# Attention output kept in feature order, softmax sums inverted on compact rows and multiplied in the projection

## What was changed

The transposes and the normalising leave attention. ScalarE's copy, still unnormalised and in feature order, is stored as rows of `attnT`, and the row of sums to `sums`. Per head the sums are loaded as 128 x 16, inverted on VectorE, and stored to `recips`. In the projection a block is loaded in feature order in 3 transfers, and 22 more spread each head's reciprocals over its feature rows; VectorE multiplies the two, ScalarE's high part and VectorE's low part are then made from SBUF. The 20 transposes of a block ahead of the projection go. The inner loops of the projection are unrolled. In the MLP the order of the first loads changes, the loads of w1's low part follow each other one at a time, and TensorE's start waits for the zeroed pads alone, not for the basis' low part.

```diff
-OUT_AT = {1: 1, 5: 0}
...
-            def store(n):
-                sp.wait_ge(ob_ready, (n + 1) * NQB)
-                dst = g["attn_scratch"][(n // H) * T:(n // H + 1) * T, (n % H) * HD:(n % H + 1) * HD].rearrange("(t p) d -> p t d", p=P)
-                sp.dma_start(dst, ob[n % 2][:, :, :]).then_inc(out_st[n % 2], 16)
+            def store(n, qb):
+                sp.wait_ge(oT_ready, n * NQB + qb + 1)
+                for x in range(2):
+                    cols = slice(qb * QB + x * 512, qb * QB + (x + 1) * 512)
+                    sp.dma_start(g["attnT"][n * HD:(n + 1) * HD, cols], oT[qb][x * VW:x * VW + HD, :]).then_inc(out_st[qb], 16)
+                    sp.dma_start(g["sums"][n:n + 1, cols], oT[qb][x * VW + HD:x * VW + HD + 1, :]).then_inc(out_st[qb], 16)
+
+            def load_sums(n):
+
+                for qb in range(NQB):
+                    sp.wait_ge(out_st[qb], 64 * (n + 1))
+                if n > 1:
+                    sp.wait_ge(recips_out, 16 * (n - 1))
+                sp.dma_start(sums[:, n % 2, :], g["sums"][n].rearrange("(p j) -> p j", p=P)).then_inc(sums_in, 16)
+
+            def store_recips(n):
+                sp.wait_ge(recips_ready, n + 1)
+                sp.dma_start(g["recips"][n].rearrange("(p j) -> p j", p=P), recips[:, n % 2, :]).then_inc(recips_out, 16)
...
-            store(NH - 1)
-            for u in range(2):
-                sp.wait_ge(out_st[u], 16 * NH // 2)
+            store(NH - 1, 1)
+            load_sums(NH - 1)
+            store_recips(NH - 1)
+            sp.wait_ge(recips_out, 16 * NH)
...
-            def out_half(n, qb, bk):
-                pe.wait_ge(oT_ready, n * NQB + qb + 1)
-                for t in range(4):
-                    last = pe.transpose(bk[:, t * P:(t + 1) * P], oT[qb][:, t * P:(t + 1) * P], ident[:, :])
-                last.then_inc(use_done, 1)
...
-            def normalise(n, qb, bk):
...
+            def reciprocals(n):
+                dve.wait_ge(sums_in, 16 * (n + 1))
+                if n > 1:
+                    dve.wait_ge(recips_out, 16 * (n - 1))
+                dve.reciprocal(recips[:, n % 2, :], sums[:, n % 2, :]).then_inc(recips_ready, 1)
...
+def head_rows():
+
+    cuts = sorted(set(range(0, D, HD)) | set(range(0, D, P)) | {D})
+    once = [(f // P, f % P, f % P + e - f, f // HD) for f, e in zip(cuts, cuts[1:])]
+    return once + [(c, p0 + rows(c), p1 + rows(c), h) for c, p0, p1, h in once if c == KC - 1]
+
+
+HEAD_ROWS = head_rows()
+IN_PARTS = 3 + len(HEAD_ROWS)
...
             def load_attention(it):
-                src = av[bass.ds(it, 1)].rearrange("a p t d -> p (a t) d")
-                sp.dma_start(oi[:, :, 0:D], src).then_inc(s["o_in"], 16)
-                sp.dma_start(oi[:, :, D:KC * P], src[:, :, full * P:D]).then_inc(s["o_in"], 16)
+
+                r0, cols = it // BPB * D, slice(it % BPB * BLK, it % BPB * BLK + BLK)
+                sp.dma_start(oi[:, 0:full, :], g["attnT"][r0:r0 + full * P, cols].rearrange("(c p) n -> p c n", p=P)).then_inc(s["o_in"], 16)
+                for p0 in (0, tail):
+                    sp.dma_start(oi[p0:p0 + tail, full, :], g["attnT"][r0 + full * P:r0 + D, cols]).then_inc(s["o_in"], 16)
+                for c, p0, p1, h in HEAD_ROWS:
+                    of = g["recips"][it // BPB * H + h:it // BPB * H + h + 1, cols]
+                    sp.dma_start(rb[p0:p1, c, :], bass.AP(tensor=of.tensor, offset=of.offset, ap=[[0, p1 - p0], [1, BLK]])
+                                 ).then_inc(s["o_in"], 16)
...
                 if nxt:
-                    s.wait(sp, "o_tr", it * KC + KC)
+                    s.wait(sp, "o_lo", it * KC + KC)
                     load_attention(it + 1)
...
-            with sp.Fori(0, NBLK - 2) as i:
+            for i in range(NBLK - 2):
                 iteration(i + 1, True, True)
...
-                    s.wait(act, "o_tr", it * KC + c + 1)
-                    act.activation(oh[:, c, :], tp[c][:, :], ACT.Copy).then_inc(s["o_hi"], 1)
+                    s.wait(act, "o_norm", it * KC + c + 1)
+                    act.activation(oh[:, c, :], oi[:, c, :], ACT.Copy).then_inc(s["o_hi"], 1)
...
             def attention_lo(it):
+                s.wait(dve, "o_in", IN_PARTS * 16 * (it + 1))
+                for c in range(KC):
+                    dve.tensor_tensor(oi[:, c, :], oi[:, c, :], rb[:, c, :], ALU.mult).then_inc(s["o_norm"], 1)
                 for c in range(KC):
                     r = rows(c)
                     s.wait(dve, "o_hi", it * KC + c + 1)
-                    dve.tensor_tensor(ol[0:r, c, :], tp[c][0:r, :], oh[0:r, c, :].bitcast(F32), ALU.subtract).then_inc(s["o_lo"], 1)
+                    dve.tensor_tensor(ol[0:r, c, :], oi[0:r, c, :], oh[0:r, c, :].bitcast(F32), ALU.subtract).then_inc(s["o_lo"], 1)
...
             load_w1(0)
-            load_high(0)
-            load_low(0)
             sp.dma_start(URI[tail:P, :, full, :], URI[0:tail, :, full, :]).then_inc(s["b1_in"], 16)
             for r in (0, RD):
                 sp.dma_start(xo[r:r + RD, 0, :], UT[:, 0:D]).then_inc(s["b1_in"], 16)
+            load_high(0)
+            load_low(0)
...
-            s.wait(pe, "pads_ready", 2)
+            s.wait(pe, "pads_ready", 1)
```

More of the change, by code:

```diff
@@ L727, in agenda @@
         items.append(("lu", n, LU_AT[p]))
-    if p in OUT_AT and n >= OUT_AT[p]:
-        items.append(("out", n - OUT_AT[p], OUT_AT[p]))
     if p == ROW_AT and n + 1 < NH:
@@ L763, in attention @@
         pr = [sb(f"probs{i}", [P, QB]) for i in range(RING)]
+        sums, recips = (sb(x, [P, 2, T // P]) for x in ('sums', 'recips'))
         mxp = sb("max_parts", [P, KT, T // MAXW])
@@ L769, in attention @@
         oT = [sb(f"outT{i}", [P, 512]) for i in range(NQB)]
-        rc = sb("recip_sum", [P, 2, KT // NQB // 2])
-        ob = [sb(f"out_tok{u}", [P, KT, HD]) for u in range(2)]
         sc = [psum(f"scoresT{i}", [P, 512]) for i in range(SCORES)]
@@ L777, in attention @@
         ones_ready, sc_done, exp_done, av_done = (sem(x) for x in ("ones_ready", "sc_done", "exp_done", "av_done"))
-        use_done, use_free, nm_ready, nmT_ready, oT_ready, v_ready, ob_ready, rc_done, chain = (
-            sem(x) for x in ("use_done", "use_free", "nm_ready", "nmT_ready", "oT_ready", "v_ready", "ob_ready", "rc_done", "chain"))
-        out_st = [sem(f"out_st{u}") for u in range(2)]
+        use_done, use_free, nm_ready, nmT_ready, oT_ready, v_ready, sums_in, recips_ready, recips_out, chain = (
+            sem(x) for x in ("use_done", "use_free", "nm_ready", "nmT_ready", "oT_ready", "v_ready", "sums_in", "recips_ready", "recips_out", "chain"))
+        out_st = [sem(f"out_st{u}") for u in range(NQB)]
         WS = sum(WIDTHS.values())
@@ L842, in _ @@
                 if n:
-                    store(n - 1)
+                    store(n - 1, 1)
                 if n % 2:
@@ L847, in _ @@
                         load_weights(n // 2 + 1)
+                store(n, 0)
+                if n:
+                    load_sums(n - 1)
                 if n + 1 < NH:
                     max_row(n + 1)
+                if n:
+                    store_recips(n - 1)
                 if n + STACKS < NH:
                     load_stacks(n + STACKS)
-            store(NH - 1)
-            for u in range(2):
-                sp.wait_ge(out_st[u], 16 * NH // 2)
+            store(NH - 1, 1)
+            load_sums(NH - 1)
+            store_recips(NH - 1)
+            sp.wait_ge(recips_out, 16 * NH)
             sp.wait_ge(w_out, 96 * SPLITS)
@@ L889, in evacuate @@
                 act.wait_ge(av_done, n * SLOTS + (qb + 1) * KT)
+                if n:
+                    act.wait_ge(out_st[qb], 64 * n)
                 act.activation(oT[qb][:, :], av[:, :], ACT.Copy).then_inc(oT_ready, 1)
@@ L993, in through_bank @@
                     max_row(h, bk)
-                elif kind == "out":
-                    out_half(h, x, bk)
                 else:
@@ L1017, in _ @@
             weighted(NH - 1, PHASES - 1)
-            through_bank("out", NH - 1, 1)
             pe.wait_ge(lrow_ready, RD + 1)
@@ L1138, in from_bank @@
                     row_copy(h, bk)
-                elif kind == "out":
-                    normalise(h, x, bk)
                 else:
@@ L1149, in _ @@
                         from_bank(*item)
-            from_bank("out", NH - 1, 1)
+                    if n and p == PHASES - 1:
+                        reciprocals(n - 1)
+            reciprocals(NH - 1)
             dve.wait_ge(lu_chain, 5 * (RD + 1))
@@ L1196, in projection @@
         wpl = sb("wp_lo", [P, KC - 1, D], F32R)
-        oi = sb("attn_tok", [P, TPB, KC * P])
+        oi = sb("attnT_in", [P, KC, BLK])
         oh = sb("attnT_hi", [P, KC, BLK], F32R)
@@ L1201, in projection @@
         xr = sb("x_resid", [P, TPB, D])
+        rb = sb("recip_rows", [P, KC, BLK])
         xn = sb("x_norm_c", [P, TPB, D])
@@ L1213, in projection @@
         tp = [psum(f"trans_ps{i}", [P, BLK]) for i in range(KC)]
```

(37 more changed lines are left out.)

## What the kernel has to compute

```python
scores = jnp.einsum('bhnd,bhmd->bhnm', q, k) * HD ** (-0.5)
attn = jax.nn.softmax(scores, axis=-1)
out = jnp.einsum('bhnm,bhmd->bhnd', attn, v)
out = out.transpose(0, 2, 1, 3).reshape(b, n, d)
return out @ w_proj + b_proj
...
x = x + gate_a[:, None, :] * _attn(_modulate(_ln(x), shift_a, scale_a), w_qkv, b_qkv, w_proj, b_proj)
h = _modulate(_ln(x), shift_f, scale_f)
h = jax.nn.gelu(h @ w_fc1 + b_fc1, approximate=True) @ w_fc2 + b_fc2
```

## Where the time went without the edit

| | |
|---|---|
| measured, median of 3 | 3971.8 us (3965.22 to 3975.33) |
| profiled execution | 3967.17 us, span 3965.4 us |
| PE, DVE, ACT busy | 3764.5, 2077.9, 1414.1 us |
| 1000 to 2500 us (attention) | PE 1500.00, DVE 1044.09, ACT 813.47 us busy, clock 1.00 |
| 2700 to 2900 us (projection) | PE busy 35.64 to 37.83 us of each 40 us, DMA share 0.51 to 0.69 |
| 2900 to 2940 us (end of projection, start of MLP) | PE 7.02 us busy |
| one block of the projection | 27.6 us (x2T stores at 2763.90 and 2901.98, five blocks apart) |

### Profiler output for the unedited kernel

The page is one execution under the profiler, slowest core; times in us unless marked ns, Lnnn a source line. Parts: engine busy times, 40 slices in busy tenths (PEclk is TensorE's granted clock), DMA queues, the critical chain, the costliest instruction groups (busy, mean ns, idle before and its releaser), DMA issues. The chain is left out here.

```text
span 3965.4 us, 46536 instructions
## 1 busy us (share of the span) xinstructions
PE 3764.5 (95%) x16630; PEld 2438.9 (62%) x16630; DVE 2077.9 (52%) x4371; ACT 1414.1 (36%) x2612; POOL 115.8 (3%) x114
## 2 busy tenths in 40 slices
PE   5799989999999999999999999979969999999998
PEld 2677765555555555555555555537758877778775
DVE  4444438766667667677676676614632232222222
ACT  0121112555555555555555555544421111111111
POOL 0000000000000000000000000000000000000000
PEclk8899987999999999999999999989989999999998
DMA  5233231222112121121212212036564343443432
GB/s 170 87 119 103 91 121 33 65 54 56 40 47 65 45 65 39 48 63 47 65 26 61 62 47 49 21 93 215 212 221 123 108 138 121 125 125 115 129 105 78
DMA packets 237542, 356.69 MB, mean 90 GB/s; under 512 B 117923, under 2 KB 128163, under 8 KB 223686
## 3 DMA queue, kind: packets, MB, share of 16 engines
q1 hardware_dynamic: 237118, 354.57, 30.1%
q10 hardware_dynamic: 264, 0.05, 0.0%
HBM read 243.50 MB, written 109.89 MB: 89 GB/s over the span
## 5 line engine op out<-in xcount | busy, mean ns | idle before, releaser
L1092 DVE TENSOR_REDUCE max_parts<-shared 128x1 f32<-128x512 f32 x2048 | 1246.6, 680 | 552.8 <-PE shared L964 552.8
L898 ACT ACTIVATE probs<-scoresT 128x512 f32<-128x512 f32 x2048 | 1056.4, 606 | 785.3 <-PE scoresT L944 772.4
L956 PE MATMUL av<-probs,v_stat 128*64 128x512 f32 x4096 | 935.1, 598 | 0.0
L944 PE MATMUL scoresT<-q_stack,k_stack 110*128 110x512 f32 x2048 | 839.8, 412 | 2.0 <-ACT probs L898 1.9
L964 PE MATMUL shared<-k_stack,q_stack 108*128 108x512 f32 x2048 | 796.5, 416 | 2.1 <-DVE basis_step L1080 1.9
L956 PEld LDWEIGHTS av<-probs,v_stat 128*64 128x64 f32 x4096 | 271.1, 136 | 494.1 <-issue 388.9
L944 PEld LDWEIGHTS scoresT<-q_stack,k_stack 110*128 110x128 f32 x2048 | 387.8, 190 | 283.1 <-issue 206.1
L964 PEld LDWEIGHTS shared<-k_stack,q_stack 108*128 108x128 f32 x2048 | 395.9, 193 | 149.2 <-DVE max_parts L1092 73.1
L1789 DVE CAST hid_hi<-hid 128x512 fp32r<-128x512 f32 x144 | 62.9, 437 | 713.5 <-ACT hid L1633 713.5
L1758 PE MATMUL acc<-hid_hi,w_ring 128*128 128x512 f32 x1296 | 417.0, 393 | 11.7 <-DMA w_ring<-w_lo_scratch 11.5
L1633 ACT ACTIVATE hid<-hid_ps,b_fc 128x512 f32<-128x512 f32 x144 | 99.2, 689 | 838.9 <-PE hid_ps L1691 838.9
(11 more groups left out here) (251 smaller groups left out, 2793.7 us busy)
## 6 DMA issues: line engine op xcount, KB each, us to landing
w_ring<-w_hi_scratch SPq DMA_DIRECT2D x144, 288.0 KB, 2.7
w_ring<-w_lo_scratch SPq DMA_DIRECT2D x144, 256.0 KB, 3.3
q_stack<-q_hi_scratch SPq DMA_DIRECT2D x64, 288.0 KB
k_stack<-k_hi_scratch SPq DMA_DIRECT2D x64, 288.0 KB
x_blk<-in_x SPq DMA_DIRECT2D x9, 1152.0 KB, 6.5
w_part<-in_L_cond_w_fc SPq DMA_DIRECT2D x32, 324.0 KB, 4.4
w_hi_scratch<-w_part_hi SPq DMA_DIRECT2D x32, 324.0 KB, 5.2
w_lo_scratch<-w_part_lo SPq DMA_DIRECT2D x32, 324.0 KB, 5.1
```

The lines of the kernel that those rows point to most:

```text
L898: act.activation(pr[i % RING][:, x * 512:(x + 1) * 512], sc[(2 * i + x) % SCORES][:, :], ACT.Exp, scale=SCALE).then_inc(exp_done, 1)
L944: pe.matmul(sc[i % SCORES][:, :], k[u][0:STK + 2, m * P:(m + 1) * P], q[u][0:STK + 2, x * 512:(x + 1) * 512], start=True, stop=True).then_ ...
L956: last = pe.matmul(av[x * VW:(x + 1) * VW, :], vst[n % 2][:, m, :], pr[i % RING][:, x * 512:(x + 1) * 512], start=(m == 0), stop=(m == KT ...
L1092: dve.tensor_reduce(mxp[:, qt, kc:kc + 1], bk[:, :], op=ALU.max, axis=AX.X).then_inc(use_free, 1)
```

## A guess before measuring

The prediction took TensorE to bound attention, busy throughout 1000 to 2500 us. Its terms, -36 +2 +18 -2 +12 -4, summed to -10 us, giving 3962 us, range 3932 to 4002.

## Measured

About level: a run takes 0.43% more time than it did.

The changed kernel takes 3986.61 us (median of six, 3981.09 to 3995.46) against 3971.05 us before: ratio 1.0043, 95% interval 1.0027 to 1.0059. It is slower by 0.43%, where a small gain was forecast. Its profiled execution took 3981.09 us, with a span of 3979.4 us against 3965.4 us.

The account below looks back on a forecast made before the run.

Parts of the forecast that it names:

- the gain of the first block's run: In the projection, the first block itself was to gain 2 us, while each inner block loses time.
- Attention, forecast -36 us: In attention, four transposes per half of a head leave always-busy TensorE, 0.58 us each half: 36 us less.
- The hand-over, forecast +2 us: At the end of attention, the last head's sums go out, back, and out again as reciprocals: about 2 us more.
- The six inner blocks, forecast +18 us: In the projection, VectorE's longer row and late reciprocal loads cost each of six inner blocks 1.3 to 4.4 us, 18 in all.
- Its lower end, 1.3 us: Per inner block, VectorE's products, split and additions delay the residual's transposes from 2787.6 to 2788.9 us at best.
- The first block, forecast +12 - 2 us: Before the first block, 23 issues of 0.37 us ahead of weights and biases, plus products, cost 12; the block gains 2.
- The MLP's opening, forecast -4 us: At the MLP's start, no wait for the small copies ending with the basis' low part, and better load order: 4 us less.
- The rival that was named: Broadcast loads land 10 us late in every inner block, queued behind the residual's load: 4015 us; no separate chance given.

## Review

### Why the prediction was wrong

The prediction was -10 us, and the profiled executions differ by +14 us. The signs of the terms were right except for two small ones, the gain of the first block's run and that of the MLP's opening; nearly every cost was too low. Of the 24 us in between, the six inner blocks carry 8.6, the first block 6.4, the MLP's opening 4.6 and attention 2.4.

**The main cause** of the loss is the spread of the reciprocals by DMA, together with the products that can start only behind it. With the 22 loads of a block left out and the products kept on a tile of ones, the kernel took 3955.6 us, 0.9965 of the time before: the change would have been a gain. With the products left out and the loads kept it took 3969.7 us, with neither 3955.3 us, with both 3986.6 us. The products cost 0.3 us alone and 17 us behind the loads.

**Attention, forecast -36 us: nearly right.** The last copy of the attention result starts 33.6 us earlier. The transposes were on the path of an engine that was always busy, and 0.58 us for a half of a head was nearly their worth (0.53 us measured over 63 halves).

**The hand-over, forecast +2 us: right**, 2.8 us.

**The six inner blocks, forecast +18 us: measured +26.6 us**, from 28.47 to 32.90 us each (the 27.6 us that the forecast took for a block had the shorter last block in its mean). The forecast set the products, the split and the additions one behind the other on VectorE, let the loads land up to 3 us late, and compared the start of the residual's transposes: 1.3 to 4.4 us a block. This step failed in three places.

- Its lower end, 1.3 us for the longer row of VectorE's work, cost nothing by itself. VectorE had a hole of 2.3 us there in which ScalarE makes the high part, and the products fit into it: 30.56 us a block with products and no loads, 30.53 with neither.
- It took the lateness of the loads as something added to a block of fixed length. In the changed kernel the block is a loop: 16.1 us from the issue of the residual's load until the reciprocals behind it have landed and the products start, and 16.6 us over the products, the split, the additions and the norm to the next such load. Loads alone fit in as well (30.59 us a block); loads and products in a row do not.
- It left TensorE's clock as it was. Without the 20 transposes TensorE waits for VectorE longer before the residual's transposes (4.0 us where it was 2.1, in the kernel with neither loads nor products), the granted clock in the stage falls from 0.98 to 0.88 (2700 to 2900 us, the kernel before and the changed one; each moment is at 2.4 or at 1.2 GHz), and these transposes take up to 4.53 us, where most took 2.40. With neither spread nor products the inner block was 30.53 us against 28.47 before, 12.4 us over six blocks; 32 useless transposes per block in that wait, in the kernel with products alone, brought the clock to 1.00, the block from 30.56 to 28.49 us, and the kernel from 3955.6 to 3946.4 us. The Trainium skill, in "TensorE: Matmul & The Clock Gate", Part 1: The HAM clock gate, says that the slow state is the default and that activity releases it; this pair of runs agrees.

How much of the 26.6 us is the clock and how much the loads with the products depends on the order in which they are taken away. Without the loads and products the clock is worth 12.4 us, and they add 14.2. With useless transposes that hold the clock up (1.00 and 0.97) they add 23.9 us, from 28.49 to 32.48 us a block, and the clock is worth 2.5 to the changed kernel: with 48 such transposes it took 3983.5 us, an interval that overlaps that of the change. So the loop is what holds the changed kernel; the clock shows its full price only when the loads are gone.

**The first block, forecast +12 - 2 us: measured +16.4 us.** The 12, priced by the issues of 22 loads ahead of the weights and biases and by the products, looks good: 11.4 us (the first product comes 29.8 us after the first load, 18.4 before). But the number was luck as far as the issues go. With five loads of the same bytes, issued in 2.7 us instead of 8.9, the first product came 31.4 us after the first load. Fewer issues alone brought nothing; what both kernels share is the 1.3 MB that these loads move ahead of the weights and biases. The 2 us of gain turned into 5 of loss. The reciprocals of the second block were issued behind the load of w1's high part, and VectorE stood still for them for 23.5 us, while the first block's residual additions, which come behind in its program, waited too. No run moved the load of w1, so its share in this wait is not shown.

**The MLP's opening, forecast -4 us: measured +0.6 us.** The forecast had two reasons, a wait taken away and a better order of the loads. The wait for the basis' low part was worth something: in the kernel before, the last of the block's own loads had landed at about 2934.0 us, from its issue and the 9.5 us to its landing, and the first product came at 2936.95. It was the order that failed. The small copies of the basis now go ahead of the block's own loads of 2432 KB, the last of which is issued 5.6 us after the MLP's first load, where it was 3.1, and takes 10.4 us to land; these loads now end the wait of 30.7 us. This is read from the two traces; no run put the old order back.

**The rival that was named**, loads that land 10 us late in every inner block because they queue behind the residual's load, pointed at the right loads with too large a size: VectorE waited 36.6 us for them in all, 23.5 of it ahead of the second block, so 2.2 us in each of the six others. Whether the place behind the residual's load is what makes them late was not tested.

It is not SyncE's issuing alone: with five loads of the same bytes instead of 22 the kernel took 3976.4 us, so about 10 of the 31 us go with the count and 21 stay with the transfers themselves. Of the 10, the trace of that kernel shows 4 in the inner blocks; the rest stays open.

### What to carry to other kernels

Work taken off TensorE is worth its length only where TensorE is the engine that never waits; in a stage that other engines pace it becomes idle time, and the clock that falls in it can make the stage longer than before (an inner block of 30.53 us where it was 28.47). A cost that fits into a hole of its engine is free, and two that each fit are not: price additions to a chain together, from what the engine waits for now. Spreading one row over many partitions by DMA is a load like any other in engine time, whatever little it reads, so price it by the bytes that it writes. Issuing it ahead of the transfers that it now stands behind is the next thing to try; no run here did.

### What the runs showed of the hardware

- Inner blocks of 28.47 us in the kernel before, with its 20 transposes of the attention result; 30.56 us without them, in the changed kernel with products and no spread loads; 28.49 us in that kernel with 32 useless transposes: at a clock of 0.98, 0.90 and 1.00.
- Rows of reciprocals read many times over moved at 215 GB/s with the DMA engines 0.87 busy, and at 212 GB/s with them 1.05 busy in five larger transfers, against 403 and 409 GB/s in the windows before. The Trainium skill, in "DMA: Bandwidth & Descriptors", under "Why a DMA increments its semaphore by 16 and not by 1", says that a transfer runs on the largest number of engines, up to 16, that divides the outermost sizes of both its sides; by an estimate from this page that is 12 for the 36 rows that most of the 22 loads write, and 16 for 128. The two shares lean that way, and if so, the nearly equal rates speak against the number of engines as the limit of these loads.
- 22 issues took SyncE 8.8 to 9.8 us in inner blocks, and 11.8 us in the second block, behind the load of w1's high part.
